# Graph network kernel: root and final products as 64-row matmuls on the two halves of the array, instead of 128-row matmuls against block-diagonal weights

### Which function is being tuned?

```python
# x: (50000, 64); 25000 edges src -> dst, sorted by dst; all float32
h = relu(layernorm(x))
x = x + L0(h)              # edge mean, two linear layers with batch norm
h = relu(layernorm(x))     # input of the part below; xs = [h]
for l in range(3):
    out1 = seg_mean((h @ lin1_w[l].T)[src], dst)
    out2 = seg_mean((h @ lin2_w[l].T)[dst], src)
    h = relu(h @ root_w[l].T + root_b[l] + out1 + out2)
    xs.append(h)
out = x + concatenate(xs, -1) @ final_w.T + final_b
```

### What was edited?

For each pair of turned tiles, one 128-row matmul against the block-diagonal matrix is replaced by two 64-row matmuls: the even tile's 64 rows with the block of the weights that lies on the upper 64 rows, the odd tile's with the block on the lower 64. The even tiles of a group all write to bank 0, the odd ones to bank 1, so a half of the group is now every second tile. Before the first matmul TensorE waits until both banks have been read, and VectorE reads bank 0 once the last even tile is done. The number of values that VectorE adds stays.

```diff
     def product(self, t, g, s):
         t.wait_ge(self.tn.kept, g + 1)
-        for h in range(2):
-            if past(g, 1):
-                t.wait_ge(self.half_added, 2 * g + h - 1)
-            for q in range(2):
-                last = self.nc.tensor.matmul(self.ps[h][:, 2 * q * self.W:2 * (q + 1) * self.W], self.tn.sb[:, s % self.tn.slots, (2 * h + q) * P:(2 * h + q + 1) * P], self.k.root(self.layer), start=True, stop=True)
-            last.then_inc(self.product_done, 1)
+        if past(g, 1):
+            t.wait_ge(self.half_added, 2 * g)
+        w = self.k.root(self.layer)
+        for q in range(H):
+            pair = self.tn.sb[:, s % self.tn.slots, q * P:(q + 1) * P]
+            for r in range(2):
+                on = slice(r * D, (r + 1) * D)
+                last = self.nc.tensor.matmul(self.ps[r][:, q * self.W:(q + 1) * self.W], pair[on, :], w[on, r * self.W:(r + 1) * self.W], start=True, stop=True)
+                if q == H - 1:
+                    last.then_inc(self.product_done, 1)
 
     def add(self, dve, g, s):
         dve.wait_ge(self.y_loaded[s], (g - s) * 4 + 16)
         if past(g, 2) and not self.ends:
             dve.wait_ge(self.z_stored[s % 2], uses(g, s) - 16)
-        for h in range(2):
-            dve.wait_ge(self.product_done, 2 * g + h + 1)
-            v = self.ps[h][:, 0:4 * self.W].rearrange("p (j w) -> p j w", j=4)
-            c = slice(h * 4 * D, (h + 1) * 4 * D)
+
+        def of(x, r):
+            return x.rearrange("p (q r d) -> p r q d", r=2, d=D)[:, r, :, :]
+        for r in range(2):
+            dve.wait_ge(self.product_done, 2 * g + r + 1)
+            v = self.ps[r][:, 0:4 * self.W].rearrange("p (q w) -> p q w", q=H)
             if not self.ends:
-                self.nc.vector.tensor_tensor(tiles(self.z[:, s % 2, c]), v[:, :, D:2 * D], self.k.root_b[:, self.layer, :].unsqueeze(1).to_broadcast([P, 4, D]), ALU.add)
-            self.nc.vector.tensor_tensor(tiles(self.y[:, s, c]), v[:, :, 0:D], tiles(self.y[:, s, c]), ALU.add).then_inc(self.half_added, 1)
+                self.nc.vector.tensor_tensor(of(self.z[:, s % 2, :], r), v[:, :, D:2 * D], self.k.root_b[:, self.layer, :].unsqueeze(1).to_broadcast([P, H, D]), ALU.add)
+            y = of(self.y[:, s, :], r)
+            self.nc.vector.tensor_tensor(y, v[:, :, 0:D], y, ALU.add).then_inc(self.half_added, 1)
```

### What does the profiler show before the change?

One profiled execution on the slowest core, in us unless ns is written; L12 is line 12 of the kernel. 1 busy time (PEld: TensorE's weight loads), 2 busy tenths in 40 slices (PEclk: granted clock), 3 DMA queues, 4 the chain that ended last, 5 costly groups with the idle time before them and its releaser, 6 DMA issues. The chain is left out here.

```text
span 4534.3 us, 77066 instructions
## 1 busy us (share of the span) xinstructions
PE 3231.0 (71%) x16827; PEld 2566.4 (57%) x16828; DVE 2971.9 (66%) x6958; ACT 1347.4 (30%) x4856; POOL 1998.2 (44%) x2507
## 2 busy tenths in 40 slices
PE   6642227759989420587889597869958888798587
PEld 1210014436743220576789596769958877688477
DVE  9977647775866891334866783356769633677686
ACT  0011101112434450133333252323424333244253
POOL 0027747630100577566775006666740276677000
PEclk9775555555999655799776558985775599778597
DMA  0013321112335781465343346643443566344354
GB/s 26 27 53 114 100 95 22 22 30 57 105 103 139 200 256 31 139 199 185 99 121 109 138 150 192 199 134 109 130 154 123 156 206 200 100 128 129 110 172 143
DMA packets 316549, 556.06 MB, mean 123 GB/s; under 512 B 64542, under 2 KB 83676, under 8 KB 315802
## 3 DMA queue, kind: packets, MB, share of 16 engines
q1 hardware_dynamic: 241962, 464.00, 31.5%
q0 software_dynamic: 56448, 52.30, 6.1%
q10 hardware_dynamic: 18032, 38.54, 2.5%
HBM read 309.80 MB, written 244.81 MB: 122 GB/s over the span
## 5 line engine op out<-in xcount | busy, mean ns | idle before, releaser
L715 POOL DMA_INDIRECT edges_land<-tab,edges_idx x784 | 765.3, 976 | 344.6 <-issue 180.1
L715 POOL DMA_INDIRECT both_land<-tab,both_idx x588 | 620.2, 1055 | 257.8 <-issue 136.1
L763 DVE TENSOR_TENSOR edges_oh_b<-kept_lanes,kept_pb 128x512 f32<-128x512 f32 x196 | 136.1, 695 | 434.6 <-PE edges_ps_r L772 423.5
L869 PE MATMUL comb_ps_agg<-msgs_of,comb_oh 128*128 x1568 | 338.9, 422 | 107.6 <-DVE comb_oh L853 107.5
L869 PEld LDWEIGHTS comb_ps_agg<-msgs_of,comb_oh 128*128 128x128 f32 x1568 | 337.3, 331 | 109.1 <-issue 108.5
L1206 PE MATMUL edges_ps_w<-kept_wt,edges_pairs_sb 128*128 128x256 f32 x1176 | 333.3, 432 | 6.4 <-ACT edges_pairs_sb L1156 4.9
L712 POOL COPY edges_idx<-kept_other 128x4 int32 (+1 forms) x196 | 48.0, 245 | 557.9 <-POOLq L84 518.8
L763 DVE TENSOR_TENSOR both_oh_b<-kept_lanes,kept_pb 128x512 f32<-128x512 f32 x147 | 101.9, 693 | 255.7 <-PE both_ps_r L772 251.3
L1206 PEld LDWEIGHTS edges_ps_w<-kept_wt,edges_pairs_sb 128*128 128x128 f32 x1176 | 238.9, 214 | 53.4 <-ACT edges_pairs_sb L1156 6.5
L772 PE MATMUL edges_ps_r<-edges_msg,edges_oh_b 128*128 128x64 f32 x1568 | 246.7, 312 | 5.2 <-DVE edges_msg L753 3.5
L772 PEld LDWEIGHTS edges_ps_r<-edges_msg,edges_oh_b 128*128 128x128 f32 x1568 | 242.2, 234 | 6.4 <-DVE edges_msg L753 3.6
(11 more groups left out here) (278 smaller groups left out, 7567.8 us busy)
## 6 DMA issues: line engine op xcount, KB each, us to landing
edges_hin<-tab SPq DMA_DIRECT2D x147, 256.0 KB
edges_y<-y_tab SPq DMA_DIRECT2D x147, 256.0 KB
y_tab<-edges_y SPq DMA_DIRECT2D x147, 256.0 KB
z_tab<-edges_z SPq DMA_DIRECT2D x147, 256.0 KB
both_zin<-z_tab SPq DMA_DIRECT2D x147, 256.0 KB
z_tab<-both_zin SPq DMA_DIRECT2D x147, 256.0 KB, 2.1
comb_zin<-z_tab SPq DMA_DIRECT2D x98, 256.0 KB, 2.9
tab<-comb_zin ACTq DMA_DIRECT2D x98, 256.0 KB, 2.4
```

Of the source, the lines that this page charges most:

```text
L715: nc.gpsimd.indirect_dma_start(out=self.land[:, s, q * D:(q + 1) * D], out_offset=None, in_=self.table, in_offset=bass.IndirectOffsetOnAxi ...
L763: self.nc.vector.tensor_tensor(self.oh[:, s % 2], self.k.lanes[:, :].unsqueeze(1).to_broadcast([P, B, P]), self.k.pb[:, self.d, bass.ds(g ...
L869: last = self.nc.tensor.matmul(self.ps[s % 2][:, j * D:(j + 1) * D], self.oh[:, s % 2, j, :], of, start=True, stop=True)
```

### How long did it take before?

| what | us |
|---|---|
| time, median of 3 runs (lowest to highest) | 4528.95 (4487.27 to 4567.66) |
| profiled execution, its span | 4534.3 |
| TensorE busy in it (weight loads) | 3231.0 (2566.4) |
| VectorE busy | 2971.9 |
| GpSimd busy | 1998.2 |
| ScalarE busy | 1347.4 |
| product of L1206 in the three gather stages, 1176 matmul records, busy | 333.3 |
| product of L1206 in the last stage, 392 matmul records, busy | 64.9 |

### What was expected?

The prediction took GpSimd to pace the gather stages at full clock and a loop without slack to bound the last stage: 4529 + 5 + 25 + 12 = 4571 us; it predicted 4565 us, range 4470 to 4660.

### Faster or slower?

The edit cost 5.1% of the run time.

The changed kernel takes 4746.44 us (median of 5 runs, 4700.64 to 4815.5), the kernel before on the same chips 4502.0 us: ratio 1.0514, interval 1.0417 to 1.0611. It is slower, by about 230 us (0.0514 x 4502). Medians here are over all runs, while every ratio and its interval compare the faster runs of the two kernels alone, so a ratio can differ from the quotient of two medians.

A forecast was written before the change was run, and what follows sets the result against it.

The forecast's parts named there:

- The gather stages lose 0 to 25 us.: Three gather stages, 147 groups: GpSimd-paced groups have slack for the product, at most 0.17 us lost each; +5 us taken.
- Sixteen records of the product take 1.94 to 2.2 us in a gather stage.: Gather-stage product: sixteen 128-column matmuls take about 2.2 us one after another, 1.94 us if load-bound, against 1.99 us before.
- the strongest way to the other side: Gather stages: array halves load and stream at once, product falls from 1.99 to about 1.1 us, kernel near 4480 us.
- The last stage loses 0.6 us per group, 1.5 us in eight groups at half clock: 37 us.: Last stage: VectorE's addition starts later, +0.6 us in 41 groups, 25 us; eight half-clock groups lose 12 us.
- The loop it named: Last stage, without slack: one-hot, segment sums, half of the product and VectorE's addition close a loop of about 4.3 us.

### Why was the prediction wrong?

The forecast was 4565 us, within 4470 to 4660, with a chance of 0.25 for slower by over 2%. The kernel took 4746.44 us, 5.1% more than before.

**The main cause.** In all three gather stages and in the last one, the 64-row product left TensorE at half clock. The gather stage was granted 0.92 before and 0.50 after, and grew from 284.6 to 326.7 us; the last stage went from 0.86 to 0.52 and from 225.1 to 323.4 us. That is 3 x 42 + 98 = 224 us of a measured loss of about 230. (The last stage with its old code took 225 to 246 us in three traces, so its part may be nearer 78 us, which is what the kernel with that stage alone changed lost.) The strongest evidence is that added work removes it. With the gather stages alone changed the kernel was 3.4% slower; with four useless 128-row matmuls per group behind the product it was level with the kernel before (ratio 1.0025), at a clock of 0.92. With the last stage alone changed it was 1.7% slower; with such matmuls, level again (0.9966), at a clock of 1.00 and with a stage of 224 us instead of 323.4.

**What in the change does it.** In the gather stages, the idle rows: with the same sixteen records, banks and waits, but all 128 rows used (the added ones meet zeros), the clock was 0.94 and the stage took 283.5 us. That also ends the overlap of the two halves, but putting even and odd tiles one after another, still with 64 rows, left the clock at 0.50 and cost 49 us more per stage, so the overlap is not the culprit. In the last stage filled rows did not suffice: with sixteen 128-row records of 64 columns the clock was 0.51 and the stage took 383 us. Nor does a single burst help: each kernel runs 24 useless 128-row matmuls once, early in the last stage, and with the 64-row product the clock fell to half again after one product, so that 48 of 49 products ran at half clock. What that stage needs to keep its clock is open, beyond that four added 128-row matmuls of 128 columns in every group give it.

**"The gather stages lose 0 to 25 us."** This is the step that failed most: they lost 126 us. The reckoning was that a GpSimd-paced group of 5.75 us has slack for the product. It has at full clock. At half clock TensorE was busy 319.66 of 320 us and needed 6.79 us per group, so it took the pace over from GpSimd, whose waits for TensorE rose from 1.2 to 17.5 us in 190 us of the stage. (The 25 is also small for its own terms: 2.2 - 1.99 = 0.21 us in 147 groups is 31 us.) The prediction read the clock of the kernel before as given and changed only the work at that clock.

**"Sixteen records of the product take 1.94 to 2.2 us in a gather stage."** Right for filled rows (2.05 us at full clock), wrong for the two halves of the array: they load and stream at the same time, 1.16 us for sixteen at full clock, against 1.99 us for the eight before. The Trainium skill says that matmuls on separate row groups run at the same time (page "TensorE: Matmul & The Clock Gate", section "Part 3: Packing small matmuls — row/col tiling"), and these rows agree. The prediction named this as the strongest way to the other side and gave it 4480 us. The mechanism came true and the sign of the time did not, because this case too was reckoned at the old clock.

**"The last stage loses 0.6 us per group, 1.5 us in eight groups at half clock: 37 us."** It lost 98 us. The loop it named (one-hot matrices, segment sums, half of the product, VectorE's addition) is real, and so is its lengthening: VectorE's addition starts 1.14 us after the product instead of 0.70 at full clock. But that is small. At half clock a group took 6.7 us before and takes 7.09 us after; at full clock about 4.3 us before and 4.7 us after:

```profile
4429.08 0.69 DVE L906 TENSOR_TENSOR last_zin<-last_mean,last_zin 128x512 f32<-128x512 f32 x1
...
4435.79 0.69 DVE L906 TENSOR_TENSOR last_zin<-last_mean,last_zin 128x512 f32<-128x512 f32 x1
```

(These rows are one group apart, at half clock before the change.) The change costs 0.4 us per group at either level, where 0.6 was taken at full clock and 1.5 at half; being at half clock costs 2.4 us. The mis-sized term is the number of groups at half clock: the prediction kept it at eight, about ten products of 49 ran so before the change, and 48 after it.

**Where the speed of the overlapped product went.** In the gather stages the product does shrink at full clock, by 0.8 us per group. GpSimd's pace hides that: 282.5 us with the clock restored, 284.6 us before. In the last stage, with its 64 columns, it doesn't shrink at all: 1.11 us for sixteen records, as for the eight before. And its first half is ready only near its end.

### What carries over to other kernels?

Before splitting a matmul into parts with fewer rows, ask whether TensorE's clock will stay up without the filled rows. Here the split halved the clock for every matmul of its stage, and a product that is 0.8 us shorter at full clock made the kernel 5% slower. Price a change on TensorE at both clock levels, and take as a rival that the level itself changes. Where a lowered clock is suspected, adding a few full 128-row matmuls that nobody reads is a quick test: if more work takes less time, the clock was the cost. In the last stage they had to stand in every group; once at its start wasn't enough.

### What did the hardware show that was not expected?

- TensorE stayed at half clock (0.50) while it was busy without a gap, 310.00 of 310 us with only the gather stages changed. The Trainium skill (page "TensorE: Matmul & The Clock Gate", section "Part 1: The HAM clock gate (the "warmup" mystery)") ties full clock to a busy array and half clock to an idle one. By that rule the changed gather stage would have run at 2.4 GHz; the measurement differs from it, and decides. Less busy stretches had the higher clock: 241.56 of 300 us at 0.92 with the filling.
- Two halves of the array, fed alternately, took 1.16 us for sixteen float32 records at full clock and 2.08 us at half, the loads overlapping as well (0.97 us for sixteen loads, as long as eight took on the whole array).
